# Two stacked attention layers, experts and a third attention layer: attention stepped tile by tile in pairs, on 64x64 tiles of the TensorE array

**Profile.** The page is one execution under the profiler, slowest core; times in us unless marked ns, Lnnn a source line. Parts: engine busy times, 40 slices in busy tenths (PEclk is TensorE's granted clock), DMA queues, the critical chain, the costliest instruction groups (busy, mean ns, idle before and its releaser), DMA issues.

```text
span 489.4 us, 7341 instructions; the slowest of 8 cores (481.9 to 489.4 us)
## 1 busy us (share of the span) xinstructions
PE 431.3 (88%) x2574; PEld 328.1 (67%) x2574; DVE 373.2 (76%) x859; ACT 214.7 (44%) x384; POOL 204.1 (42%) x255
## 2 busy tenths in 40 slices
PE   4697989897599876979876989999999999999884
PEld 4476767575388654569655757887788877776653
DVE  5657788999776899676899977897876535568975
ACT  1554453543555332565443422423254475554340
POOL 8008665565430753540665600030000218778630
PEclk9988998999799999789998999999999999999998
DMA  5461100510000007400000001700000000000010
GB/s 151 119 142 46 64 1 1 105 37 1 1 1 1 0 1 207 116 1 1 0 2 0 0 1 41 198 1 1 2 0 1 0 1 0 3 1 0 2 53 33
DMA packets 26868, 16.39 MB, mean 33 GB/s; under 512 B 12984, under 2 KB 26064, under 8 KB 26832
## 3 DMA queue, kind: packets, MB, share of 16 engines
q1 hardware_dynamic: 26832, 15.93, 12.1%
HBM read 14.87 MB, written 1.06 MB: 33 GB/s over the span
## 4 chain that ended last, share of the span: by engine, by line
PE 46%; DVE 33%; SPq 5%; issue 5%; POOL 4%; ACT 4%; DMA 2%; DVEq 0%; POOLq 0%
PE pair_ps L638 6%; PE prT_ps L835 5%; PE proj_ps L638 5%; PE scores_ps L835 5%; PE y_ps L710 4%; PE pair_ps L692 4%; DVE den L1694 4%; DVE rs_a L1437 4%; PE pair_ps L864 3%; PE scores_ps L666 3%; PE y_ps L864 3%; DVE y_sb L1569 3%; DVE X L1597 3%; DVE rs_a L1436 3%; DVE sc L1674 2%
## 5 line engine op out<-in xcount | busy, mean ns | idle before, releaser
L1333 POOL TENSOR_TENSOR sc<-sc,mx 128x520 f32<-128x520 f32 x48 | 51.6, 1076 | 106.9 <-DVE mx L1684 106.9
L692 PE MATMUL pair_ps<-prT,vBD 128*128 128x512 f32 x96 | 55.5, 661 | 13.0 <-ACT oT L1054 7.5
L666 PEld LDWEIGHTS scores_ps<-kBD,qT 128*64 128x64 f32 x768 | 42.1, 139 | 29.2 <-issue 26.8
L710 PE MATMUL y_ps<-wo_late,oT 128*128 128x256 f32 x240 | 55.9, 385 | 0.3 <-ACT oT L1054 0.3
L666 PE MATMUL scores_ps<-kBD,qT 128*64 128x128 f32 x768 | 53.1, 283 | 0.0
L1342 POOL TENSOR_TENSOR pr<-sc,rc 128x512 f32<-128x512 f32 x48 | 51.5, 1074 | 0.0
L1067 ACT ACTIVATE sc<-sc 128x520 f32<-128x520 f32 x48 | 30.2, 635 | 47.6 <-POOL sc L1333 47.5
L710 PEld LDWEIGHTS y_ps<-wo_late,oT 128*128 128x128 f32 x240 | 45.1, 193 | 7.5 <-issue 1.2
L1694 DVE TENSOR_REDUCE den<-sc 128x8 f32<-128x520 f32 x48 | 32.9, 686 | 16.4 <-ACT sc L1067 15.8
L1328 POOL MEMSET sc<- 128x8 f32 (+1 forms) x50 | 5.6, 112 | 92.1 <-PE y_ps L864 60.5
L1323 POOL TENSOR_TENSOR bm<-bias_late,mk 128x512 f32<-128x512 f32 x32 | 43.0, 1346 | 0.0
(11 more groups left out here) (319 smaller groups left out, 1014.8 us busy)
## 6 DMA issues: line engine op xcount, KB each, us to landing
wq_landing<-in_L_cond_Wq SPq DMA_DIRECT2D x3, 1024.0 KB, 7.1
X<-in_x SPq DMA_DIRECT2D x4, 256.0 KB, 4.9
wo_early<-in_L_cond_Wo SPq DMA_DIRECT2D x1, 1024.0 KB, 8.8
wo_late<-in_L_cond_Wout SPq DMA_DIRECT2D x1, 1024.0 KB, 7.4
wo_early<-in_L_cond_w_down SPq DMA_DIRECT2D x1, 1024.0 KB, 7.3
wq_landing<-in_L_cond_w_gate SPq DMA_DIRECT2D x2, 512.0 KB, 9.6
qT<-in_L_cond_w_up SPq DMA_DIRECT2D x2, 512.0 KB, 8.2
wo_late<-in_L_cond_Wo SPq DMA_DIRECT2D x1, 1024.0 KB, 7.3
```

The costliest lines, as they stand in the source:

```text
L666: last = nc.tensor.matmul(scores_ps[b * S:(b + 1) * S, 2 * n:2 * n + 2, :].rearrange("p h j -> p (h j)"), qT[:, par, n, t * P + b * S:t * ...
L692: nc.tensor.matmul(pv_ps, vBD[:, u % 2, t, b].rearrange("p h d -> p (h d)"), prT[:, :, b * S:(b + 1) * S], start=True, stop=True).then_inc ...
L710: last = nc.tensor.matmul(y_bank(tile), oT[:, tile % 2, n, :], w["wo"][:, n, :], start=(n == 0), stop=(n == NP - 1))
L1333: nc.gpsimd.tensor_tensor(sc[:, heads, :], sc[:, heads, :], mx[:, heads].unsqueeze(2).to_broadcast([P, HALF, S + 1]), ALU.subtract).then_i ...
```

**Timings so far.**

| what | us |
|---|---|
| median of 3 runs | 494.83 (494.0 to 499.59) |
| span of the profiled execution, slowest core | 489.4 (cores 481.9 to 489.4) |
| TensorE matmul busy | 431.3 (88%) |
| VectorE busy | 373.2 (76%) |
| ScalarE busy | 214.7 (44%) |
| GpSimd busy | 204.1 (42%) |
| mean granted TensorE clock, slowest core | 0.962 |
| chain that ended last | PE 46%, DVE 33%, queues and issue about 10%, POOL 4%, ACT 4% |

**Task.**

```python
# attention, layers L0 and L3 (16 heads of 64, one key and value for all heads)
xn = layernorm(x, g_in)
q = (xn @ Wq) * 64 ** -0.5
k, v = split(xn @ Wkv)
k, v = concat(null_kv[0], k), concat(null_kv[1], v)
sim = q @ k.T + concat(null_attn_bias, attn_bias)
sim = where(causal_mask, neg, sim)
sim = where(mask_p, sim, neg)
x = x + layernorm((softmax(sim) @ v) @ Wo, g_out)
# layer L1: the same with q and k normalised to length 1, learned scales, temperature 8,
# and a bias from a small network of the relative position
# layer L2: router (top 2 of 8) and experts, 256 -> 128 -> 256, and 2 shared chunks
y = sum(w_e * ((leaky(x @ gate_e) * (x @ up_e)) @ down_e)) + shared(x)
```

**Patch.**

- Attention is a pipeline of 24 steps, one for each tile; projections are made for pairs of tiles (256 columns) and spread over the steps by a static plan. The borders of layers L0 to L1 are no longer special.
- Scores of one tile are 32 products of a 64x64 weight tile with 64 columns, on the four quadrants of the array, in place of 16 of 128x64 with 128 columns. The mask comes first, as 4 bf16 products with 512 columns, accumulated in PSUM.
- Values of one tile are 4 products of 64x64 with 512 columns on the four quadrants, in place of 2 of 128x128 with 512 columns.
- Values now come after the scores of the step, not before and between them.
- GpSimd takes the inverse square roots (one power instruction each) and the last multiply and add of the layer's output; ScalarE applies the normalisation from PSUM. GpSimd no longer adds the mask to the bias.
- The leaky rectifier of the experts is one ScalarE function in place of a ScalarE and a VectorE operation. Weight buffers, loads and PSUM banks are laid out anew for this.

```diff
             def scores(...):
-                for n in range(half * NP // 2, (half + 1) * NP // 2):
-                    for b in range(SEQ):
-                        last = nc.tensor.matmul(
-                            scores_ps[b * S:(b + 1) * S, 2 * n:2 * n + 2, :].rearrange("p h j -> p (h j)"),
-                            qT[:, par, n, t * P + b * S:t * P + (b + 1) * S],
-                            kBD[:, par, t, b].rearrange("p h j -> p (h j)"), start=True, stop=True)
+                for b in range(SEQ):
+                    for r in range(2):
+                        row, k = slice(r * S, (r + 1) * S), slot_head(b, r)
+                        mask = maskb[row, mask_of[layer(s)], s % NT, :].unsqueeze(1).to_broadcast([S, NP, S])
+                        nc.tensor.matmul(sc_ps[b * S:(b + 1) * S, k], sequence[row, b, :], mask,
+                                         start=True, stop=False, skip_group_check=True)
...
+                for n in range(NP):
+                    for b in range(SEQ):
+                        at = t * P + b * S
+                        for r in range(2):
+                            row, k = slice(r * S, (r + 1) * S), slot_head(b, r)
+                            keys = kU[row, m % 2, at:at + S] if r or cosine(s) else kvT[row, m % 2, t * SEQ + b, 0, :]
+                            last = nc.tensor.matmul(sc_ps[b * S:(b + 1) * S, k, n, :], qT[row, m % 2, n, at:at + S],
+                                                    keys, start=False, stop=(n == NP - 1),
+                                                    skip_group_check=True)
             def values(...):
-                nc.tensor.matmul(pv_ps, vBD[:, u % 2, t, b].rearrange("p h d -> p (h d)"), prT[:, :, b * S:(b + 1) * S],
-                                 start=True, stop=True).then_inc(pv_done, 1)
+                for b in range(SEQ):
+                    for r in range(2):
+                        row, c = slice(r * S, (r + 1) * S), slot_head(b, r)
+                        last = nc.tensor.matmul(pv_ps[c * DH:(c + 1) * DH, b, :], vD[row, m % 3, t * SEQ + b, :],
+                                                prT[row, :, b * S:(b + 1) * S], start=True, stop=True, skip_group_check=True)
+                    last.then_inc(pv_done, 1)
             # TensorE
+            def step(s):
+                scores(s)
+                if due(s - 2, s):
+                    values(s - 2)
+                if due(s - 1, s):
+                    probs_transposed(s - 1)
+                if due(s - 2, s):
+                    out_projection(s - 2)
+                items(s)
...
             # GpSimd
+            def y_norm(s):
...
+                linked(ts(y_var[:, at:at + 1], y_mv[:, at, 1:2], EPS, None, ALU.add))
+                linked(tt(y_rstd[:, at:at + 1], y_var[:, at:at + 1], minus_half[:, 0:1], ALU.pow))
+                ts(y_shift[:, at:at + 1], y_mv[:, at, 0:1], y_rstd[:, at:at + 1], -1.0, ALU.mult, ALU.mult).then_inc(y_normed, 1)
+            def finish_y(s):
...
+                linked(tt(yt[:, s % 2, :], yt[:, s % 2, :], W[layer(s)]["gout"], ALU.mult))
+                tt(x_of(s), x_of(s), yt[:, s % 2, :], ALU.add).then_inc(x_done, 1)
+            def step(s):
+                if due(s - 3, s):
+                    finish_y(s - 3)
+                for k in range(2):
+                    shift(s, k)
...
+                for k in range(2):
+                    normalise(s, k)
+                if due(s - 2, s):
+                    y_norm(s - 2)
             # VectorE
+            def step(s):
+                for k in range(2):
+                    score_max(s, k)
...
+                sums(s, 0)
+                if due(s - 2, s):
+                    y_stats(s - 2)
+                sums(s, 1)
...
+                items(s)
             # experts, VectorE
-                linked(tt(act[c % 2], gate_ps[c % 2], act[c % 2], ALU.max))
                 ins = tt(hid[c % 2], act[c % 2], up_ps[c % 2], ALU.mult)
```

More of the change, by code:

```diff
@@ L69 @@
[L69 to L84, removed]
@@ L120, in follows_late, with layer, cosine, schedule @@
-def follows_late(u):
-    return before(u) is not None and late(u - 1)
-FILL_TILE = TPG + 1
+LAYERS = ["L0", "L1", "L3"]
+TILES = len(LAYERS) * NT
+MOE_TILES = 2 * NT
+PAIRS = TILES // 2
+LAST = TILES - 1
+def layer(s):
+    return LAYERS[s // NT]
+def cosine(s):
+    return layer(s) == "L1"
+PRO, MOE, END = -1, MOE_TILES - 2 + 100, MOE_TILES - 2 + 101
+def schedule():
+    plan = {PRO: [("xT", 0, 0), ("kv", 0, 0), ("q", 0, 0), ("kvt", 0, 0), ("q", 0, 1), ("q", 0, 2), ("q", 0, 3)],
+            0: [("xT", 1, 0), ("kv", 1, 0), ("q", 1, 0), ("kvt", 1, 0), ("q", 1, 1), ("q", 1, 2), ("pos", 0, 0)]}
+    for m in range(2, MOE_TILES // 2):
+        plan[2 * m - 3] = [("xT", m, 0), ("q", m - 1, 3), ("kv", m, 0), ("q", m, 0)]
+        if cosine(2 * m - 2):
+            plan[2 * m - 3] += [("qs", m - 1, 1)]
+        plan[2 * m - 3] += [("kvt", m, 0)]
+        plan[2 * m - 2] = [("q", m, 1)] + ([("kT", m, 0)] if cosine(2 * m) else []) + [("q", m, 2)]
+        if cosine(2 * m):
+            plan[2 * m - 2] += [("qs", m, 0)]
+    plan[1] += [("pos", 1, 0)]
+    plan[4] = [("pos", 2, 0)] + plan[4] + [("pos", 3, 0)]
+    plan[6] = [("rows", 0, 0)] + plan[6] + [("rows", 1, 0)]
+    m = MOE_TILES // 2
+    plan[2 * m - 3] = [("q", m - 1, 3), ("qs", m - 1, 1)]
+    plan[MOE] = [("xT", m, 0), ("xT", m + 1, 0)]
+    plan[END] = [("kv", m, 0), ("q", m, 0), ("kvt", m, 0), ("q", m, 1), ("q", m, 2), ("q", m, 3)]
+    plan[2 * m] = [("kv", m + 1, 0), ("q", m + 1, 0), ("kvt", m + 1, 0), ("q", m + 1, 1), ("q", m + 1, 2)]
+    for m in range(m + 2, PAIRS):
+        plan[2 * m - 3] = [("xT", m, 0), ("q", m - 1, 3), ("kv", m, 0), ("q", m, 0), ("kvt", m, 0)]
+        plan[2 * m - 2] = [("q", m, 1), ("q", m, 2)]
+    plan[2 * PAIRS - 3] = [("q", PAIRS - 1, 3)]
+    order = [PRO] + list(range(MOE_TILES)) + [MOE, END] + list(range(MOE_TILES, TILES))
+    listed, count = {}, 0
+    for at in order:
+        listed[at] = []
+        count += count % 2 if at == END else 0
+        for entry in plan.get(at, []):
+            bank = 0 if at == MOE else count % 2
+            listed[at].append(entry + (bank,))
+            count += 1
+    return order, listed
@@ new lines, with nth, bank_of, in_bank_before @@
+SLOTS, ITEMS = schedule()
+ALL_ITEMS = [(at, item) for at in SLOTS for item in ITEMS[at]]
+INDEX = {item[:3]: n for n, (at, item) in enumerate(ALL_ITEMS)}
+def nth(kind, m, n=0):
+    return INDEX[kind, m, n]
+def bank_of(kind, m, n=0):
+    return ALL_ITEMS[nth(kind, m, n)][1][3]
+def in_bank_before(index, bank):
+    return sum(item[3] == bank for at, item in ALL_ITEMS[:index])
+def items_until(at):
+    return sum(len(ITEMS[slot]) for slot in SLOTS[:SLOTS.index(at)])
+def freed(kind, m, n=0):
+    bank = bank_of(kind, m, n)
+    return bank, in_bank_before(nth(kind, m, n), bank) + 1
@@ L128, with queries_freed @@
+def queries_freed(m):
+    last = {}
+    for n in range(4):
+        bank, count = freed("q", m, n)
+        last[bank] = count
+    return list(last.items())
+X_AHEAD = NT - 3
 FRONT = 5
@@ L267, in program @@
+        act = [qT[:, 1, 2 * n:2 * n + 2, :].rearrange("p c n -> p (c n)") for n in range(2)]
+        hid = [qT[:, 1, 4 + 2 * n:6 + 2 * n, :].rearrange("p c n -> p (c n)") for n in range(2)]
         logitsT = sq[:, 0, :]
@@ new lines, in wait_freed, with wait_bank @@
+            def wait_freed(kind, m, n=0):
+                bank, count = freed(kind, m, n)
+                pe.wait_ge(item_free[bank], count)
+            def wait_bank(at, kind, m, n, bank):
+                earlier = in_bank_before(nth(kind, m, n), bank)
+                if earlier:
+                    pe.wait_ge(item_free[bank], earlier)
+                if at == MOE:
+                    pe.wait_ge(front_free, NG * FRONT)
+                elif at == END and bank:
+                    pe.wait_ge(hid_ready, NG * NCH)
+                elif at not in (PRO, END) and bank and due(at - 1, at):
+                    pe.wait_ge(prT_ready, 2 * at)
@@ new lines, in out_projection @@
+            def out_projection(s):
+                w = W[layer(s)]
+                if s % NT == 0:
+                    pe.wait_ge(w_rest_landed[layer(s)], REST_LOADS)
+                if s == 0:
+                    pe.wait_ge(logits_ready, 1)
+                pe.wait_ge(oT_ready, 2 * s + 2)
+                if s == LAST:
+                    pe.wait_ge(item_free[0], in_bank_before(len(ALL_ITEMS), 0))
+                elif s:
+                    pe.wait_ge(y_taken, s)
+                for n in range(NP):
+                    last = nc.tensor.matmul(y_bank(s), oT[:, s % 2, n, :], w["wo"][:, n, :], start=(n == 0), stop=(n == NP - 1))
+                last.then_inc(y_done, 1)
@@ new lines, in items, with take_out @@
+            def items(at):
+                for each in ITEMS[at]:
+                    item(*each)
+            def take_out(s):
+                for b in range(SEQ):
```

(142 more changed lines are left out.)

1750 lines of the change are left out of this document (743 added, 1007 removed).

**Estimate beforehand.** TensorE was taken to bound the experts and last layer, trading the lead with VectorE in the first two. Busy 431.3 - 27 + 10 - 12, about 402, plus 36 idle and some 5 above span gave 443 us, range 418 to 472.

**Outcome.** The edit cost 4.6% of the run time.

The changed kernel took 516.83 us (median of 4 runs, 515.58 to 522.49), the kernel before beside it 496.16 us. The ratio is 1.0458, with a 95% interval of 1.0321 to 1.0596: slower. The forecast of 443 us, and its range of 418 to 472, missed by far and on the wrong side. In some runs the cores of one die or both showed a lower clock than otherwise and took some per cent longer; the medians count them, the ratios and comparisons leave them out.

A forecast was written before the change was run, and what follows sets the result against it.

The forecast's parts named there:

- Less work for TensorE: Attention products on four quadrants: values halve from 55.5 us, minus 27; scores and mask, with doubled records, plus 10.
- A steady clock gives back 12 us: First two layers: a steady clock gives back 6% of TensorE's 217.6 us busy, minus 12.
- the borders of units: First two layers: unit ends where TensorE and VectorE swap the lead and VectorE runs Newton chains; predicted to leave.
- Idle time shrinks from 58 to 36 us: Whole kernel: TensorE's idle time falls from 58 us to 36, as Newton steps and borders of units leave.
- the key norms: Layer L1: waits for the chains of key norms, kept at about 12 us of the remaining idle time.
- The last layer keeps TensorE full: Last layer: TensorE bounds it; experts and last layer were busy for 113.0 of 115 us and 86.1 of 90.
- The other side, 510 us: Small products issue-bound at 69 ns a record, scores plus 53; 1.5 us waits in 24 steps, plus 36; slower 0.07.
- the sum that gave 443: Whole kernel: TensorE busy 431.3 - 27 + 10 - 12, about 402; idle 36; span 438; runs some 5 above.

The follow-up runs named there:

- the queues mended: Changed kernel with transposed x copied first, products for the queries' powers, position start inside step 0 and experts' constants in steps 9 to 12: 482.85 us, one comparable run.

**Why the prediction was wrong.**

The prediction took 29 us from TensorE's busy time (values -27, scores and mask +10, clock -12), expected its idle time to shrink by 22, and came to 443 us. Measured were 516.8 against 496.2.

**Main cause.** The pipeline by single tiles gives GpSimd, ScalarE and VectorE short jobs in one fixed order per step, and TensorE, whose own work fell by about 30 us on the core compared, waits for the last of them: idle 58 us before, 86 after, and some 34 us lost to a lower clock where 16 were lost before. In the first two layers GpSimd is often the late one: the power that gives the inverse root takes 1.72 us for 128x8 values, and it stands, with constants, masks and the end of older tiles, ahead of the subtraction that everything else waits for; ScalarE then copies the next pair's x only behind the exponentials. Two runs show it directly. With only the copy of x moved ahead of exponentials and sums, the kernel took 505.0 us. With a product in place of the 16 powers, it took 501.8. With both, and two one-off jobs moved, the best of six runs took 482.9, less than the kernel before; like the run before it, that kernel leaves out the inverse root, and its figure rests on this one run. What it won stands in the start and the first layer, 129.8 us where the kernel before took 151.4 and the changed one 152.8. The last layer and the tail, slower than before by 15.7 and 4.6 us, stayed so.

**Less work for TensorE: right for the values, mis-sized for scores and mask.** Values were to fall by 27 us and fell by 28.3 (55.5 to 27.2). Scores were to rise by 8, for twice the number of records at some 40 ns; a record took 17 ns at the full clock, a tile 1.10 us in place of 1.97, and the products of the scores fell by 23 us (53.1 to 29.9). The mask was to cost "a few" and cost 10.8. Together they came to minus 12 where plus 10 was forecast. With scores and values put back on the full array, the changed kernel got slower still (525.2 us, one run), so these products are not what cost the time, though its clock was higher (0.927 to 0.946, against 0.860 to 0.918) and its idle time on the core compared lower (64 us, against 86).

**A steady clock gives back 12 us: wrong in sign.** I took the low clock of the first two layers (0.93 to 0.94) for something that ends with the borders of units. On the same core it fell to 0.88 and 0.89 there, and over the whole span 18 us more were lost to it. It fell in a wait: TensorE stood still from 137.7 to 143.1 us, and the granted clock was 1.2 GHz from 142.4 us on. With the waits filled by dead products, the clock of that core was 0.961 again and its span 10.9 us shorter (on three others the span changed by -7.0 to +0.8 us). The Trainium skill ("TensorE: Matmul & The Clock Gate", Part 1: The HAM clock gate) says that "the default state is throttled, and activity releases the throttle"; the trace agrees, with 0.918 before and 0.961 after filling.

**Idle time shrinks from 58 to 36 us: the step that failed.** The forecast counted what leaves VectorE (it did leave, 373 to 249 us) and the waits at the borders of units, kept 12 us for the key norms and 24 for start, tail and the rest, and put the waits inside the steps of the new pipeline at nothing, without following one step through the queues. Measured were 86 us. The first two layers alone had 45 us (before: 30), L0 31.1 of them where it had 14.6. Taking 124 us off VectorE brought no gain while TensorE waited for what stood in the order of three queues. The first wait of 11.1 us is of the same kind: ScalarE holds the copy of x behind work of step 0, and VectorE's queue for step 0 stands behind the start of the position network. On one core of the run with products for the powers, that start waited 9.7 us for its loads, and TensorE's first wait was 19.6 us; with this job moved into the step it was 2.2 to 2.4 us on the two cores looked at. Another part came from the cheaper products themselves: the output projection waited 14.9 us for ScalarE's copy of the values (5.6 with the quadrants undone), and 16.0 with the queues mended.

**The last layer keeps TensorE full: wrong.** The forecast took the last layer as bounded by TensorE and gave it no new waits. It had been busy for 61.6 of 61.8 us from tile 16 to tile 23, and was now busy for 65.0 of 77.5. Half of the projections that had run in the stretch of the experts moved into these steps (projections here: 13.8 us busy before, 23.9 after), and 12.5 us of waits came with them. The mended queues took only 2 us off this stretch (75.1), and the tail stayed at 35.7 us, against 30.9 before. With the quadrants undone the stretch was longer still (87 us), so they are not the cause. What would mend these two was not tried, and their cause stays open.

**The other side, 510 us: near in size, wrong in kind.** It rested on 69 ns a record for the small products, which took 17 at the full clock, and on 1.5 us of waits a step. Of the two only the waits came: 28 us more idle in 24 steps, 1.2 us each. That its figure lies near the measured one is luck: scores that fell by 23 us where it has them rise by 53 were made up for by waits and a clock that were worse than the forecast's. Its own terms, put into the sum that gave 443, also come to some 522 us and not 510.

What stays open beside the last layer and the tail: how the 20.7 us between the medians divide. On the core compared the loss is 16 us. The slowest core had in addition long stretches at a clock of 0.81, which not every run has; the best run, in which no core's mean clock was under 0.909, took 515.6 us. The new order of TensorE's own step and the projections by 256 columns were not tested by themselves.

**What to carry to other kernels.**

When a change makes the busiest engine's work smaller, don't add up what it saves before you have followed one step through the queues of the others in their program order: list for each wait what stands ahead of its releaser, and put what the busiest engine needs next at the head. Work moved to an idle engine is not free if that engine's first instruction in the step is on the chain: keep one-off jobs and slow functions behind it. Each wait of several microseconds of TensorE can cost a second time, through the clock of what follows. And compare neighbouring stages together when work has moved between them: L0 by itself looked 14 us slower here, start and L0 together only 1.4.

**What the runs showed of the hardware.**

- GpSimd's power on 128x8 fp32 took 1717 ns, a product of the same shape and operands 268 ns. On 128x1 the power took 575 ns.
- 64 records of fp32 products with 64 columns on four quadrants took 1.10 us at the full clock, 32 records with 128 columns on two column halves 1.97 us. Four products with 512 columns on the quadrants (8 records) took 1.03 us together.
- Filling TensorE with 33.6 us of products that nobody reads made a core faster, 494.5 us in place of 505.4 (one execution of each), with the clock at 0.961 in place of 0.918.
- The clock had a third level on some cores. Core 1, then core 2, in the same stretch of the changed kernel:

```profile
110.00:145.00 35.00, 31.34 (x295) 24.70 (x293) 15.60 (x38) 15.18 (x28) 21.96 (x35) 0.81 0.24 65
154.40:273.20 118.80, 111.18 (x986) 91.26 (x981) 58.60 (x126) 48.49 (x84) 76.46 (x89) 0.70 0.07 19
```
```profile
110.00:141.00 31.00, 25.45 (x288) 20.62 (x288) 14.87 (x36) 14.49 (x26) 20.99 (x33) 1.00 0.27 70
```

Core 1 ran layer L1 at 0.70 and took 118.8 us for it, core 2 at 0.89 and took 105.8. The Trainium skill ("TensorE: Matmul & The Clock Gate", Part 1) tells of a peak-current limit that holds a whole die at 13/16 of the clock. The level agrees (0.81); that it holds a whole die does not: core 2 is on the same die and was at 1.00. In this execution the level came in pairs of cores: cores 0 and 1 here, and cores 4 and 5 in windows between 260 and 275 us, where cores 6 and 7 were not at it.
